# Token-mixing attention in 32x32 parts of the TensorE array, and one tile pair scheduled ahead of the other

**Profiler page.** One profiled execution on the slowest core, in us unless ns is written; L12 is line 12 of the kernel. 1 busy time (PEld: TensorE's weight loads), 2 busy tenths in 40 slices (PEclk: granted clock), 3 DMA queues, 4 the chain that ended last, 5 costly groups with the idle time before them and its releaser, 6 DMA issues.

```text
span 250.6 us, 3792 instructions
## 1 busy us (share of the span) xinstructions
PE 230.5 (92%) x1438; PEld 200.7 (80%) x1438; DVE 175.2 (70%) x366; ACT 118.0 (47%) x217; POOL 66.5 (27%) x115
## 2 busy tenths in 40 slices
PE   6879999899999999589898998999999899998993
PEld 6779998788888888464457998989897678897882
DVE  1406975999999999979558778788888546233214
ACT  1433685283192592301960476760752287216411
POOL 5000070000000008830992397910003200322011
PEclk9979999999999999999999999999999999999999
DMA  7999999999709100000000000000000000000101
GB/s 254 278 249 337 228 215 312 226 242 214 217 9 308 30 0 0 1 3 0 0 0 0 3 1 0 3 0 3 1 3 0 1 3 0 0 3 0 42 0 42
DMA packets 8695, 20.20 MB, mean 81 GB/s; under 512 B 1239, under 2 KB 6630, under 8 KB 7143
## 3 DMA queue, kind: packets, MB, share of 16 engines
q1 hardware_dynamic: 8647, 19.96, 30.0%
q10 hardware_dynamic: 30, 0.02, 0.0%
HBM read 19.44 MB, written 0.52 MB: 80 GB/s over the span
## 4 chain that ended last, share of the span: by engine, by line
PE 46%; DVE 31%; DMA 11%; ACT 6%; issue 5%; SPq 0%; ACTq 0%; DVEq 0%
PE psA L1267 7%; DMA diag_space<-in_x 6%; DMA region_x<-in_x 5%; PE psB L1255 4%; PE psA L1500 4%; PE psA L1426 4%; DVE comb L976 4%; DVE kx L820 4%; PE psA L1378 3%; DVE region_raw L806 3%; DVE kx L806 3%; PE psB L1426 3%; PE psA L1604 3%; PE psA L1403 3%; PE psA L1517 3%
## 5 line engine op out<-in xcount | busy, mean ns | idle before, releaser
L1267 PE MATMUL psA<-region_wT,region_xT 128*128 128x256 f32 x256 | 60.5, 380 | 0.0
L1267 PEld LDWEIGHTS psA<-region_wT,region_xT 128*128 128x128 f32 x256 | 46.4, 191 | 5.1
L820 DVE TENSOR_TENSOR kx<-region_xT 128x1024 f32<-128x1024 f32 x16 | 19.0, 1219 | 12.7 <-ACT region_xT L536 12.7
L536 ACT ACTIVATE region_xT<-psB 128x512 f32<-128x512 f32 (+3 forms) x36 | 18.0, 545 | 20.2 <-PE psB L1255 20.2
L976 DVE STREAM_TRANSPOSE comb<-region_wT 32x128 f32<-32x128 f32 x64 | 19.3, 302 | 0.8
L407 POOL MEMSET kx<- 128x1024 f32 x4 | 3.6, 954 | 58.8 <-DVE comb L839 58.8
L549 ACT ACTIVATE region_raw<-region_raw 128x2048 f32<-128x2048 f32 x8 | 15.3, 1912 | 6.2 <-DVE region_raw L854 6.2
L854 DVE SCALAR_TENSOR_TENSOR region_raw<-blocksum,region_xT 128x2048 f32<-128x2048 f32 x8 | 18.0, 2286 | 0.2
L806 DVE TENSOR_TENSOR region_raw<-region_raw 128x2048 f32<-128x2048 f32 (+2 forms) x12 | 17.2, 1434 | 0.3
L1255 PE MATMUL psB<-ident,region_x 128*128 128x128 f32 x96 | 14.8, 297 | 2.7 <-DMA region_x<-in_x 2.7
L1255 PEld LDWEIGHTS psB<-ident,region_x 128*128 128x128 f32 x96 | 13.0, 155 | 4.4 <-DMA region_x<-in_x 2.9
(11 more groups left out here) (196 smaller groups left out, 467.9 us busy)
## 6 DMA issues: line engine op xcount, KB each, us to landing
region_x<-in_x SPq DMA_DIRECT2D x5, 1024.0 KB, 16.1
region_raw<-in_L_tok_conv_w SPq DMA_DIRECT2D x4, 1024.0 KB, 12.7
diag_space<-in_x SPq DMA_DIRECT2D x2, 1024.0 KB, 20.1
region_x<-in_L_attn_w SPq DMA_DIRECT2D x2, 1024.0 KB, 6.3
region_x<-in_x SPq DMA_DIRECT2D x1, 960.0 KB
proj_space<-in_L_tok_proj_w SPq DMA_DIRECT2D x1, 768.0 KB, 15.7
region_raw<-in_L_attn_Wk SPq DMA_DIRECT2D x2, 256.0 KB, 9.2
region_raw<-in_L_attn_Wv SPq DMA_DIRECT2D x2, 256.0 KB, 9.4
```

Source lines behind the costliest of these rows:

```text
L536: last = nc.scalar.activation(dst[:, g0:g1, :, 0:n1], src[:, g0:g1, :, 0:n1], ACT.Copy)
L820: made = tree(V.tensor_tensor(out=buf[:, 4 * half:4 * half + 4, :], in0=xT[:, i % 2, k:k + 4, :], in1=xT[:, i % 2, k + 4:k + 8, :], op=op))
L1267: last = M(psA[:, i % 2, 0:D], xT[:, i % 2, 2 * q + k, dh * P:(dh + 1) * P], wT[:, 2 * q + k, dh, :], start=(q == 0 and k == 0 and dh == 0 ...
```

**Old kernel.**

| | before |
|---|---|
| time, median of 3 runs (lowest to highest) | 252.81 us (252.26 to 253.75) |
| the profiled execution: its time, its span | 252.29 us, 250.6 us |
| TensorE (PE) busy | 230.5 us, 92% |
| VectorE (DVE) busy | 175.2 us, 70% |
| ScalarE (ACT) busy | 118.0 us, 47% |
| GpSimd (POOL) busy | 66.5 us, 27% |
| chain that ended last, by engine | PE 46%, DVE 31%, DMA 11%, ACT 6%, issue 5% |
| mean granted TensorE clock | 0.991 |

**Reference program.**

```python
q = proj_heads(Wq, bq); k1 = ...; k2 = ...; v1 = ...; v2 = ...   # each x + x @ W.T + b
S1 = jnp.einsum('bhnd,bhne->bhde', k1, v1) / n
S2 = jnp.einsum('bhnd,bhne->bhde', k2, v2) / n
v1m = v1.mean(axis=2, keepdims=True)
v2m = v2.mean(axis=2, keepdims=True)
S12 = S1 * S2
y1 = q @ S1 * v2m
y2 = S12.sum(axis=2, keepdims=True)
y3 = q @ S2 * v1m
y4 = q @ S12
out = y1 * g1 + y2 * g2 + y3 * g3 + y4 * g4      # then layer norm, @ Wo.T + bo, residual
```

**Change tried.**

- Attention products no longer use spread keys and transposed queries. `s_step` multiplies 32 tokens by 32 features of keys with the values of 256 columns at a time, in the sixteen 32x32 parts of the array, and leaves the plain and the mixed states of a half tile in four PSUM banks with two products a head pair; `query_step` does the same with queries that are made features-first (`queries`, `q_out`).
- ScalarE masks both kinds of state in two instructions (`smix_step`); VectorE multiplies them in one (`s12_step`).
- Spread buffers, their memsets, the copies of keys and the transposes of queries are gone.
- The order: the first tile pair goes through projection, keys, values and all four of its steps first; the second pair's projection, keys and values, and the first pair's output layer and routed block come between the steps 3 and 4.
- VectorE does the token bias and norms of the first pair before the maxima and the squares of tile 3.
- Two groups of matmuls that only kept TensorE active, before the first pair's spiral filter, are gone, and buffers and banks are placed anew.

```diff
-        h = region_raw[:, 0:1024].rearrange("p (t f) -> p t f", t=4)
-        haux = region_raw[:, 1024:2048].rearrange("p (t f) -> p t f", t=4)
-        u = region_raw[:, 2048:3072].rearrange("p (t f) -> p t f", t=4)
-        y = region_raw[:, 3072:4096].rearrange("p (t f) -> p t f", t=4)
+        h = region_x[:, 0:1024].rearrange("p (t f) -> p t f", t=4)
+        haux = region_x[:, 1024:2048].rearrange("p (t f) -> p t f", t=4)
+        u = region_x[:, 2048:3072].rearrange("p (t f) -> p t f", t=4)
+        y = region_x[:, 3072:4096].rearrange("p (t f) -> p t f", t=4)
...
-        s12 = region_wT[:, 4096:5120].rearrange("p (s f) -> p s f", s=2)
-        smix = region_wT[:, 5120:6144].rearrange("p (s f) -> p s f", s=2)
-
-        vxp = [region_xT[:, 4096:6144].rearrange("p (v b f) -> p v b f", v=2, b=4),
-               proj_space[:, 0:2048].rearrange("p (v b f) -> p v b f", v=2, b=4)]
-        vxm = [region_xT[:, 6144:8192].rearrange("p (v b f) -> p v b f", v=2, b=4),
-               region_wT[:, 6144:8192].rearrange("p (v b f) -> p v b f", v=2, b=4)]
+        vx = [region_xT[:, 4096:8192].rearrange("p (v b f) -> p v b f", v=4, b=4),
+              region_wT[:, 4096:8192].rearrange("p (v b f) -> p v b f", v=4, b=4)]
...
+        trees = sb("trees", [P, KB * D])
+        sum_tree = trees[:, 0:KB * D // 2].rearrange("p (k f) -> p k f", f=D)
+        max_tree = trees[:, KB * D // 2:KB * D].rearrange("p (k f) -> p k f", f=D)
+        s12 = trees[:, 0:1024].rearrange("p (s r x) -> p s r x", s=2, r=4)
+        s1mix = trees[:, 1024:3072].rearrange("p (s r x) -> p s r x", s=2, r=4)
+        smix = s1mix[:, :, :, P:2 * P]
...
         def kv_bank(t, j):
-            return psA[:, 2 * ((t + 1) % 2) + j, :]
+
+            return (((psA, 2), (psA, 3)), ((psA, 0), (psA, 1)), ((psB, 0), (psA, 0)), ((psA, 1), (psA, 2)))[t][j]
+
+        def bank(which):
+            return which[0][:, which[1], :]
+
+        def sum_bank(t):
+            return bank(((psB, 0), (psB, 3), (psA, 3), (psA, 3))[t])
+
+        def T_bank(st, pr):
+
+            return bank({(T_WO, 0): (psB, 3), (T_FFN, 0): (psB, 3), (T_SPIRAL, 0): (psA, 0)}.get((st, pr), (psB, 2 + pr)))
+
+        def wo_bank(pr):
+            return bank(((psB, 1), (psA, 3))[pr])
+
+        def ffn_bank(pr):
+            return bank(((psB, 2), (psA, 3))[pr])
+
+        def step_banks(n):
+
+            return psB if (n % 2 == 0) == (n < STEPS // 2) else psA
...
-            sp.wait_ge(quad_T, TILES * QUADS)
+            sp.wait_ge(ssq_done, TILES)
...
             pool.wait_ge(masks_made, 1)
-            for t in range(TILES):
-                if t == 1:
-                    residual_bo(0)
-                    residual_bo(1)
-                expand_plain(t)
-                scaled_queries(t)
-                if t >= 2:
-                    diagonals(t - 2)
+            expand_plain(0)
+            expand_plain(1)
+            residual_bo(0)
+            filter_powers()
+            last_rows()
+            expand_plain(2)
+            expand_plain(3)
+            diagonals(0)
+            diagonals(1)
...
+            tile_a(3, ((1, lambda: conv_out(1)), (3, lambda: square(2, 0)), (4, lambda: square(2, 1)), (6, lambda: std(0))))
...
+            def q_out(pr):
+
+                act.wait_ge(q_done, pr + 1)
+                act.wait_ge(g_col_made, 1)
+                cols = slice(2 * P * pr, 2 * P * (pr + 1))
+                for hh in range(DH):
+                    ps = psB[:, 1, 2 * P * hh:2 * P * (hh + 1)]
+                    nc.scalar.activation(qT[:, hh, cols], ps, ACT.Identity, bias=vec('L0_attn_bq', hh)).then_inc(q_made, 1)
+                    nc.scalar.activation(qaT[:, hh, cols], ps, ACT.Identity, scale=g_col[:, 0, hh:hh + 1],
+                                         bias=g_col[:, 1, hh:hh + 1]).then_inc(q_made, 1)
 
...
+            def smix_step(n):
+
                 if n >= 2:
                     act.wait_ge(y_done, n - 1)
                 act.wait_ge(s_done, n + 1)
-                head_masked(s12[:, n % 2, :], psA[:, 0, :], mask_head64).then_inc(s1_masked, 1)
-
-            def mix_step(n):
-                act.wait_ge(smix_done, n + 1)
-                head_masked(smix[:, n % 2, :], psB[:, 0, :], mask_head).then_inc(smix_masked, 1)
...
             ln_sqrt(LN_TOK, 0)
             ln_sqrt(LN_ATTN, 0)
+            conv_out(TILES - 1)
+            conv_comb_out(1)
             evac_T(T_ATTN, 0)
-            ln_sqrt(LN_TOK, 1)
-            ln_sqrt(LN_ATTN, 1)
+            q_out(0)
+            std(1)
+            decay()
             act.wait_ge(masks_made, 1)
-            act.wait_ge(kx_zero, 4)
-            spread_keys(0)
-            evac_T(T_ATTN, 1)
-            spread_keys(1)
             expand_mixed(0)
             expand_mixed(1)
-            for n in range(STEPS):
-                if n == 6:
-                    ln_sqrt(LN_FFN, 0)
-                s1_step(n)
-                if n == 7:
-                    preload(ACT.Gelu_apprx_tanh)
-                    gelu(0)
-                if n == 5:
-                    ln_sqrt(LN_Y, 0)
-                mix_step(n)
-                if n == 7:
-                    preload(ACT.Sqrt)
-                if n in (1, 3):
-                    spread_keys(n // 2 + 2)
-                if n in (2, 4):
-                    expand_mixed(n // 2 + 1)
-                if n == 5:
-                    evac_T(T_WO, 0, 'L0_attn_ln_g', 'L0_attn_ln_b')
-                if n == 6:
-                    evac_T(T_FFN, 0)
+            preload(ACT.Sqrt)
+            ln_sqrt(LN_TOK, 1)
+            smix_step(0)
+            ln_sqrt(LN_ATTN, 1)
+            smix_step(1)
+            smix_step(2)
+            smix_step(3)
+            evac_T(T_ATTN, 1)
+            ln_sqrt(LN_Y, 0)
+            q_out(1)
+            evac_T(T_WO, 0, 'L0_attn_ln_g', 'L0_attn_ln_b')
+            ln_sqrt(LN_FFN, 0)
+            expand_mixed(2)
+            evac_T(T_FFN, 0)
+            preload(ACT.Gelu_apprx_tanh)
+            gelu(0)
+            expand_mixed(3)
+            smix_step(4)
+            preload(ACT.Sqrt)
             u_sqrt(0)
             ln_sqrt(LN_L1, 0)
+            smix_step(5)
+            smix_step(6)
+            smix_step(7)
...
-            for i in (2, 3):
-                summed = sums(i)
-                centre(i, summed)
-                maxima(i)
-                if i == TILES - 1:
-                    inverse_magnitude()
-                    plus_identity(0)
-                sum_squares(i)
-            plus_identity(1)
+            summed = sums(2)
+            centre(2, summed)
+            maxima(2)
+            sum_squares(2)
+            summed = sums(3)
+            centre(3, summed)
...
+            def s12_step(n):
+
+                dve.wait_ge(smix_masked, n + 1)
...
+                V.scalar_tensor_tensor(out=s12[:, n % 2], in0=s1mix[:, n % 2, :, 0:P], scalar=1.0 / (NB * NB), in1=step_banks(n)[:, :, 2 * P:3 * P],
+                                       op0=ALU.mult, op1=ALU.mult).then_inc(s12_made, 1)
...
+                ps = step_banks(n)[:, :, 3 * P:4 * P].rearrange("p g (b i) -> p g b i", b=4)
...
             dve.wait_ge(rows_in, 16 * (len(ROWS) + 5))
             tok_bias(0)
+            inverse_magnitude()
+            plus_identity(0)
+            query_scales()
             dve.wait_ge(bpos_made, 1)
             tok_norm(0)
+            plus_identity(1)
             plus_identity(2)
             normalise(LN_ATTN, 0, h, u)
+            maxima(TILES - 1)
             plus_identity(3)
             plus_identity(4)
-            for part, factor in ((slice(0, 2), 1.0 / (NB * NB)), (slice(2, 4), 1.0)):
-                V.tensor_scalar(g_rows[:, part, :].rearrange("p a (h e) -> p (a h) e", h=HEADS),
-                                g_raw[:, part, :].rearrange("p a h -> p (a h)").unsqueeze(2).to_broadcast([P, 2 * HEADS, D // HEADS]),
-                                factor, None, ALU.mult)
+            V.tensor_scalar(g13[:, :, :].rearrange("p a (h e) -> p (a h) e", h=HEADS),
+                            g_raw[:, 0:2, :].rearrange("p a h -> p (a h)").unsqueeze(2).to_broadcast([P, 2 * HEADS, D // HEADS]),
+                            1.0 / (NB * NB), None, ALU.mult)
             step(V.tensor_scalar(R['L1_ffn_SCB'], R['L1_ffn_SCB'], 1.0 / 127.0, None, ALU.mult))
-
+            kv_bias_add(0)
+            sum_squares(TILES - 1)
+            kv_bias_add(1)
+            mix_values(0)
+            mix_values(1)
             tok_bias(1)
-            q_bias_add(0)
             tok_norm(1)
+            s12_step(0)
             normalise(LN_ATTN, 1, h, u)
-            kv_bias_add(0)
-            q_bias_add(1)
-            kv_bias_add(1)
-            for t in (2, 3):
-                mix_values(t - 2)
-                q_bias_add(t)
-                kv_bias_add(t)
-            for t in (2, 3):
-                mix_values(t)
-            spread_queries(0)
-            for n in range(STEPS):
-                if n == 5:
```

(235 more changed lines are left out.)

195 lines of the change are left out of this document (83 added, 112 removed).

**Estimate beforehand.** TensorE, with VectorE close behind, was taken to bound attention. The spiral filter would start near 177 us, not 190.7, with 60 us unchanged after it: 252.8 - 13.5, about 239.5 us; predicted 240 us, range 234 to 247.

**Effect.** Slower: a run takes 4.1% more time than it did.

The changed kernel took 264.06 us (median of 4 runs, 262.3 to 266.3), beside 253.03 us for the kernel before (252.3 to 253.8). The ratio is 1.041, with a 95% interval of 1.032 to 1.051. It is slower by 10 to 11 us, and the forecast of 240 us, with its range of 234 to 247, is missed on the other side. Since its runs lie that far apart, a gain against it is uncertain by some 2 us.

A forecast was written before the change was run, and what follows sets the result against it.

The forecast's parts named there:

- TensorE's work per step: Attention steps: TensorE's 5.4 us a step would become 1.5 us for state products and 1.0 us for queries.
- 3.3 us for each attention step: Attention: a loop of hand-overs through four engines, with two steps in flight, would take 3.3 us a step.
- the first pair's spiral filter came later than forecast: End of the attention steps: the spiral filter was to start near 177 us, where it was 190.7.
- First attention step near 120 us: Start of attention: first step near 120 us, before at 136.4, with TensorE finishing the convolution only near 100 us.
- Starting the first pair's bias early: Before attention: pair 0's token bias, at 101.3 us behind tile 3's maxima and squares, could run near 91 us.
- Between steps 3 and 4: Mid-attention: output residual near 147 us, step 4 near 157 us, after the second pair's keys and values, expansions and GELU.
- The rival: Attention and dense layers: TensorE at half clock, in-order queues putting the pairs in series, 256 us; chance of slower 0.04.
- the 17 us saved in the steps: Eight attention steps: 5.4 less 3.3 us each would save 17 us, lost if the slower case came.

**Why the prediction was wrong.**

**The main cause.** The kernel got slower because the attention steps, freed of TensorE work, became a serial hand-over of 6.0 us each (state product 2.4, ScalarE masks 1.3, VectorE product 0.7, VectorE sums 1.4), hardly shorter than the 6.2 us a step took before with other work inside it (49.9 us for eight, 136.4 to 186.3), while that other work was taken out and put in series; because a wait for late weights delayed the start; and because TensorE's clock fell to half after such waits. Two moves on VectorE show that these waits, with the clock that falls behind them, carry it: with the sums of a step ahead of the next step's product the kernel took 258.5 us, with the last two weight evacuations ahead of tile 3's maxima 257.5 us, with both 253.6 us, against 262.6 us for the change (median without its slowest run) and 253.4 us for the kernel before.

**What the half clock costs.** It follows the waits and lengthens what comes after them. With dummy work in the two waits ahead of the steps, and nothing else changed, the kernel took 258.1 us, so half clock there is worth some 5 us. An estimate from durations at the two levels in the traces: 5.9 us ahead of the steps, 2.7 us in three state products on the chain (2.38 us each against 1.48) and 1.7 us in the spiral filter (6.46 against 4.78), over 10 us, about as much as the loss. So the kernel in its own order at full clock might well be level with the one before; no run shows it, and how the loss divides between the waits themselves and the clock that follows them stays open. The two moves took away only a part of the half clock (mean 0.92 to 0.93, from 0.90 to 0.91) and yet the whole loss.

**TensorE's work per step: right.** 1.5 us for the state products and 1.0 for the queries were forecast; at full clock they took 1.48 and 1.06 us. 64 instructions of 256 columns in 32x32 parts took 1.48 us; eight array-wide ones of that width (L1241, 93.74 to 95.47 us in the changed kernel) followed each other by 0.22 us, and 64 at that pace would make 13.8 us. Total busy time fell on every engine, as forecast.

**3.3 us for each attention step: this failed.** It halved a loop of five parts, two of them without a price, by assuming two steps in flight. The order of the programs allows none: the next step's state product waits for the sums that empty its PSUM banks, those stand behind VectorE's product of the step between, and that waits for the step's own state product. The loop has to be added up, not overlapped: 6.0 us measured, of which half clock on the state product is 0.9. Steps 0 to 3 took 21.0 us, where the forecast had 13, and steps 4 to 7 took 24.8 us, where its times leave 20: together about 13 of the 26 us by which the first pair's spiral filter came later than forecast (203.0 us, not 177). With the order turned a loop took 5.35 us at half clock and 4.0 at full, still more than 3.3. TensorE's part of a step fell at full clock from 5.4 us to 2.5, but a VectorE sum took 351 ns before and after, and masks, product and sums are 3.4 of the 6.0 us.

**First attention step near 120 us: this failed too; it came at 134.6 us.** These 14.6 us are the larger part of the 26. Some 3.5 us of this were a wait for weights that VectorE evacuated only after tile 3's maxima (TensorE sat idle for 4.2 us up to 108.3 us, and for 0.7 us with the evacuations moved), about 5 us were queries, keys and the projection at half clock (11.8 us against 8.8, and 7.35 against 5.34), about 1.5 us late frames in this execution. Most of the rest is VectorE's squares of tile 3, which stand between the two tiles' key biases and took from 117.4 to 124.2 us, so that the second value sum waited 4.5 us; the forecast gave them no time there. No run moved them, so what they cost is read from the trace and not tested. Starting the first pair's bias early was right (94.0 us, before 101.3), but bought little of this, since TensorE and the weights were not ready.

**Between steps 3 and 4: right.** 22.5 us measured, 24 us by the forecast's times (133 to 157 us). The time was foreseen, and still this stretch is the hidden price of the new order: before, the first pair's output layer and routed block ran beside steps that kept TensorE busy.

**The rival was named, and its chance was too low.** The forecast gave half clock and in-order queues that lock the two pairs into a series as the way to 256 us, by the loss of the 17 us saved in the steps, with a chance of 4% for slower. Half clock was a supposition then, since the kernel before shows 1.00 in the whole stage (101 to 195 us); the changed kernel shows 0.50, from 142 to 158 us among others. Both came, and the mechanism is the right one; its sum left out the late start (14.6 us) and put 17 us on the steps, where they came to about 13. With dummy work in nearly all waits, some of it inside the loop, the clock was 0.973 and the kernel took 256 to 257 us in its two faster runs; but there the loop had grown to 6.6 and 7.4 us, so the run shows neither what the clock alone is worth nor that it isn't the cause.

**What the forecast's gain would have needed.** With both moves the kernel is only level with the one before, 13.6 us above the forecast: its first state product came at 125.8 us (forecast 120), and the filter 64.5 us after it (forecast 57). The best run, both moves and dummy work in three waits, had a clock of 0.73 between 130 and 155 us and took 251.1 us. By the forecast's own times the sum is 252.8 less 13.7, or 239.1 us, and not 239.5, which changes nothing.

**What to carry to other kernels.**

When a change takes work from the engine that bounds a stage, write down the loop that is left, in each engine's program order, and add its parts before dividing by steps in flight; a buffer that the next step needs and a queue position on another engine can make the sum serial, as here with 6.0 us a step. Work woven under a busy engine has to be counted in full when that engine's work is taken away: here 22.5 us between steps 3 and 4. A wait of a few microseconds on TensorE had a second price in the clock here (a wait of 4.2 us, then queries and keys in 11.8 us and not 8.9), so the cheapest repair is an earlier producer, as here one move on VectorE worth 5 us.

**What the runs showed of the hardware.**

- The granted clock has two levels here. In the changed kernel, of the 198 windows of 1 us from 20 to 218 us, 146 show 1.00, 42 show 0.50, and the other 10 lie at a change from one to the other; in the kernel before all 198 show 1.00.
- A float32 product of the program stands as two instructions in these profiles and a transpose as one: in the kernel before, the 12 products of the second pair's projection stand as 24 (12 from 102.06 us and 12 from 108.22), the 32 products in 32x32 parts at 189.40 us as 64, and the 20 dummy transposes at 186.15 us, which took 2.35 us, as 20. The 48 full-array instructions of a step in the forecast are thus 24 products.
- TensorE was busy for 11.2 of 16 us between 142 and 158 us of the changed kernel, in 32x32 parts up to 155.6 us, and its clock stayed at 0.50. Before the change, between 104 and 110 us, it was busy for 3.2 of 6 us with array-wide work and kept 1.00. So in these two stretches the busy time of the profile doesn't tell which level was granted.
- What dummy work brought depended on its place: 62 transposes in two waits ahead of the steps brought 4.4 us (262.6 to 258.1). With 78 more, 46 of them in waits of the steps off their loop and 32 on it, the runs lay at 255.8 to 261.6 us, no clear gain over that, and the loop grew from 6.0 to 6.6 us.
- The loop of a step in the turned order took 5.35 us at a granted clock of 0.50 and 4.0 us at 1.00: state product, query product and VectorE's four sums, the last 1.5 us at either level.
- Four expansions of one tile on GpSimd took 7.55 us while VectorE summed the squares of tile 3, and 4.03 us in the second pair. They were not on the chain, and the cause was not tried.
